# One subtraction on VectorE and one selection on GpSimd for a head pair's decay mask

### What does this kernel compute?

```python
cum = jnp.cumsum(a, axis=2)                      # per head, within a chunk
cumT = cum.transpose(0, 1, 3, 2)
diff = cumT[..., :, None] - cumT[..., None, :]   # [l, s]
mask = jnp.tril(jnp.ones((CHUNK, CHUNK), bool))
decay = jnp.where(mask, jnp.exp(jnp.where(mask, diff, 0.0)), 0.0)
scores = jnp.einsum('bclhg,bcshg->bchls', Cc, Bc) * decay * dtT[:, :, :, None, :]
Y_intra = jnp.einsum('bchls,bcshp->bclhp', scores, Xc)
```

### Which lines change?

The constant `mask` goes. VectorE subtracts over all eight squares with one operation, in which `cum` is broadcast along the 128 columns; it stands ahead of tile 4's three taps, which are no longer interleaved. GpSimd then writes -1e30 where l < s with one selection over all eight squares: between the moves of the next pair's tiles 0 and 1, or, in the last pair of a block, right after the copy of the state. The exponential waits for that selection.

```diff
@@ -91,7 +91,7 @@
         tabs = {n: sb(n, [P, H * NC]) for n in
                 ("u", "nu", "nab", "rel", "v", "d2", "rc", "s1", "sq", "po", "dt", "a", "cum", "e", "w", "ws", "dl")}
         cumT = sb("cumT", [H * NC, P])
-        ident, tri, sfx, ones, mask = (sb(n, [P, P]) for n in ("ident", "tri", "sfx", "ones", "mask"))
+        ident, tri, sfx, ones = (sb(n, [P, P]) for n in ("ident", "tri", "sfx", "ones"))
         cw = sb("cw", [P, XBC // P, CONV])
         cw3 = sb("cw3", [P, XBC // P])
         cb = sb("cb", [P, XBC // P])
@@ -120,7 +120,7 @@
             "const_in const_set dt_staged dt_cut_hi dt_cut_lo staged0 staged1 staged2 staged3 hi_cut lo_cut cw_set a_set neg_a "
             "x_in sumsq var rstd x_scaled xT_tr x_hi x_lo dt_full dt_chain v_exp tab_full tab_read tab_exp w_set "
             "cum_out cum_in tail_zero h_zero "
-            "pj_full evac head tail conv0 conv1 silu xT b0T b1T sc_full s_full y_full yi_full b_evac exp masked xs g h yst ysum hc0 "
+            "pj_full evac head tail conv0 conv1 silu xT b0T b1T sc_full s_full y_full yi_full b_evac exp less_cum masked xs g h yst ysum hc0 "
             "z_full z_silu gated gsq gvar grstd y_scaled yT_tr y_hi y_lo xres_in o_full ln_a ln_b ln_st ln_ag ln_v ln_r ln_out stored").split()}
 
         def hc_view(t):
@@ -253,19 +253,28 @@
 
         @block.gpsimd
         def _(pool):
-            for t, v in ((ident, 0.0), (tri, 1.0), (sfx, 1.0), (ones, 1.0), (mask, 0.0), (half, -0.5)):
+            for t, v in ((ident, 0.0), (tri, 1.0), (sfx, 1.0), (ones, 1.0), (half, -0.5)):
                 pool.memset(t[:, :], v).then_inc(S["const_set"], 1)
-            pool.wait_ge(S["const_set"], 6)
+            pool.wait_ge(S["const_set"], 5)
             for t, op, fill, base, step, mult in ((ident, ALU.not_equal, 1.0, 0, -1, 1),
                                                   (tri, ALU.is_ge, 0.0, 0, 1, -1),
-                                                  (sfx, ALU.is_gt, 0.0, 0, -1, 1),
-                                                  (mask, ALU.is_ge, FAR, 0, 1, -1)):
+                                                  (sfx, ALU.is_gt, 0.0, 0, -1, 1)):
                 pool.affine_select(out=t[:, :], in_=t[:, :], compare_op=op, fill=fill, base=base,
                                    pattern=[[step, P]], channel_multiplier=mult).then_inc(S["const_set"], 1)
 
-            def project(blk, j, par, before_last=None):
+            def mask_future(it):
+
+                diff = cumB[:, :, :].rearrange("p h (c l) -> p (h c) l", c=NC)
+                pool.wait_ge(S["less_cum"], it + 1)
+                pool.sem_inc(S["pool_held"], 1)
+                pool.affine_select(out=diff, in_=diff, compare_op=ALU.is_ge, fill=FAR, base=0,
+                                   pattern=[[0, 2 * NC], [1, P]], channel_multiplier=-1).then_inc(S["masked"], 1)
+
+            def project(blk, j, par, before_last=None, masked=None):
                 it = blk * PAIRS + j
                 for t in range(TILES):
+                    if t == 1 and masked is not None:
+                        mask_future(masked)
                     if t == TILES - 1 and before_last:
                         before_last()
                     g = it * TILES + t
@@ -292,10 +301,12 @@
                 pool.wait_ge(S["h"], it * 8)
                 pool.sem_inc(S["pool_held"], 1)
                 pool.tensor_copy(hc[:, 0, :], hst[:, bass.ds(j, 1), :].rearrange("p a b -> p (a b)")).then_inc(S["hc0"], 1)
+                if not more:
+                    mask_future(it)
                 if next_too:
                     input_power(blk + 1)
                 if more:
-                    project(blk, j + 1, 1 - par, add_y)
+                    project(blk, j + 1, 1 - par, add_y, it)
                 else:
                     add_y()
 
@@ -431,7 +442,7 @@
                 mm.then_inc(S["yi_full"], 1)
                 fill(4)
 
-            pe.wait_ge(S["const_set"], 10)
+            pe.wait_ge(S["const_set"], 8)
 
             def turn_input(blk):
 
@@ -663,7 +674,7 @@
                 silu(blk, j, par, TILES - 1)
                 if more:
                     evac(blk, j + 1, 1 - par, 1)
-                act.wait_ge(S["masked"], it * 8 + 8)
+                act.wait_ge(S["masked"], it + 1)
                 act.wait_ge(S["g"], it * 2)
                 act.activation(dec[:, :, :], cumB[:, :, :], ACT.Exp).then_inc(S["exp"], 1)
                 if more:
@@ -945,16 +956,11 @@
                     if dst is xD:
                         dve.wait_ge(S["ysum"], it)
                     dve.tensor_tensor(chp(dst), chp(tp[0]), by, ALU.mult).then_inc(S["xs"], 1)
-                conv(blk, j, par, TILES - 1, (0,))
-
                 dve.wait_ge(S["cum_in"], it * 16 + 16)
-                for h in range(2):
-                    for c in range(NC):
-                        if h == 0 and c in (1, 3):
-                            conv(blk, j, par, TILES - 1, ((c + 1) // 2,))
-                        part = cumB[:, h, c * P:(c + 1) * P]
-                        dve.scalar_tensor_tensor(out=part, in0=part, scalar=tabs["cum"][:, bass.ds(j * 2 * NC + h * NC + c, 1)],
-                                                 in1=mask[:, :], op0=ALU.subtract, op1=ALU.min).then_inc(S["masked"], 1)
+                diff = cumB[:, :, :].rearrange("p h (c l) -> p (h c) l", c=NC)
+                dve.tensor_tensor(diff, diff, tabs["cum"][:, bass.ds(j * 2 * NC, 2 * NC)].unsqueeze(2).broadcast_to([P, 2 * NC, P]),
+                                  ALU.subtract).then_inc(S["less_cum"], 1)
+                conv(blk, j, par, TILES - 1)
                 if more:
                     for t, k in ((0, 0), (0, 1), (1, 0), (0, 2), (1, 1)):
                         conv(blk, j + 1, 1 - par, t, (k,))
```

### What does the profiler show before the change?

How to read it: one execution, slowest core, us unless ns; L and a number is a source line. 1 busy time by engine, 2 the same in 40 slices (tenths; PEclk the granted TensorE clock), 3 DMA queues, 4 the chain that set the end, 5 groups by cost and what they waited for, 6 DMA issues and landing times. The chain is left out here.

```text
span 2839.7 us, 59139 instructions
## 1 busy us (share of the span) xinstructions
PE 2633.7 (93%) x18775; PEld 1742.1 (61%) x18836; DVE 2213.0 (78%) x4641; ACT 1725.4 (61%) x2330; POOL 927.2 (33%) x1153
## 2 busy tenths in 40 slices
PE   3999999999999999999999999938999999999974
PEld 1665666566566566566566566527667667666642
DVE  7886887887887787788688688644888878878875
ACT  6664665565566466466466466452777767767753
POOL 1221211221222222122122122102566656656654
PEclk7999999999999999999999999959999999999997
DMA  7000100100100100100100010070000000000000
GB/s 247 23 30 27 50 22 27 50 22 30 53 23 30 46 23 22 61 23 22 54 23 29 27 35 22 34 281 15 13 24 24 16 24 24 16 24 24 16 12 15
DMA packets 47540, 112.45 MB, mean 40 GB/s; under 512 B 5344, under 2 KB 5984, under 8 KB 46432
## 3 DMA queue, kind: packets, MB, share of 16 engines
q1 hardware_dynamic: 47328, 109.65, 11.3%
HBM read 92.60 MB, written 17.04 MB: 39 GB/s over the span
## 5 line engine op out<-in xcount | busy, mean ns | idle before, releaser
L722 DVE SCALAR_TENSOR_TENSOR m_xbc<-m_raw,m_cw,m_xbc 128x512 f32<-128x512 f32 x960 | 704.6, 748 | 125.3 <-ACT m_xbc L565 71.6
L152 PE MATMUL m_pj<-m_xhi,m_whi 128*128 128x512 f16 x1280 | 488.2, 381 | 16.4 <-DVE m_wlo L701 15.4
L152 PE MATMUL m_pj<-m_xlo,m_whi 128*128 128x512 f16 x1280 | 487.7, 381 | 0.0
L152 PE MATMUL m_pj<-m_xhi,m_wlo 128*128 128x512 f16 x1280 | 487.6, 381 | 0.0
L564 ACT ACTIVATE m_raw<-m_pj 128x512 f32<-128x512 f32 x320 | 191.3, 598 | 272.2 <-PE m_pj L152 271.7
L281 POOL COPY m_tails<-m_raw 128x3 f32 (+1 forms) x320 | 125.1, 391 | 634.2 <-ACT m_xbc L565 628.5
L571 ACT ACTIVATE m_xbc<-m_xbc 128x512 f32<-128x512 f32 x320 | 202.1, 632 | 177.4 <-DVE m_xbc L722 176.8
L565 ACT ACTIVATE m_xbc<-m_pj,m_cb,m_cw 128x512 f32<-128x512 f32 x320 | 247.9, 775 | 0.0
L152 PEld LDWEIGHTS m_pj<-m_xhi,m_whi 128*128 (+1 forms) x1280 | 132.1, 103 | 142.7 <-DVE m_wlo L701 15.8
L152 PEld LDWEIGHTS m_pj<-m_xhi,m_wlo 128*128 (+1 forms) x1280 | 125.8, 98 | 153.0 <-issue 3.3
L152 PEld LDWEIGHTS m_pj<-m_xlo,m_whi 128*128 (+1 forms) x1280 | 125.9, 98 | 125.8 <-issue 2.8
(11 more groups left out here) (266 smaller groups left out, 6320.5 us busy)
## 6 DMA issues: line engine op xcount, KB each, us to landing
m_cumB<-cums SPq DMA_DIRECT2D x64, 512.0 KB, 3.7
m_xin<-in_x SPq DMA_DIRECT2D x8, 1024.0 KB, 6.2
m_decG<-in_x SPq DMA_DIRECT2D x8, 1024.0 KB, 5.4
a_big<-x SPq DMA_DIRECT2D x32, 256.0 KB, 2.7
out<-a_ob SPq DMA_DIRECT2D x32, 256.0 KB, 2.0
m_ybuf<-in_winT SPq DMA_DIRECT2D x6, 1024.0 KB, 5.5
m_xbc<-in_winT SPq DMA_DIRECT2D x6, 1024.0 KB, 5.8
a_big<-in_w1T SPq DMA_DIRECT2D x2, 2048.0 KB, 20.1
```

The costliest lines, as they stand in the source:

```text
L152: mm = eng.matmul(out, a(k), b(k), start=(k == 0 and a is (xhi_ if swap else whi_) and b is (whi_ if swap else xhi_)), stop=(k == n - 1 an ...
L722: dve.scalar_tensor_tensor(out=acc, in0=raw[slot][:, k:k + T], scalar=cw[:, bass.ds(ch, 1), k], in1=acc, op0=ALU.mult, op1=ALU.add).then_i ...
```

### What were the times without the change?

| | |
|---|---|
| time, median of 3 runs | 2838.2 us (2837.46 to 2838.37) |
| span of the profiled execution | 2839.7 us |
| TensorE matmul busy over the span | 2633.7 us (93%) |
| VectorE busy | 2213.0 us (78%) |
| ScalarE busy | 1725.4 us (61%) |
| GpSimd busy | 927.2 us (33%) |
| L956 (the eight operations), x512 | 150.8 us busy, mean 347 ns |
| TensorE waiting in the mixer for a ScalarE tile (L571, L581, L565) | 21.3 us, 12 times |
| TensorE waiting in the mixer for VectorE (L947) | 3.7 us, 4 times |

### What happened to the run time?

Slower: a run takes 2.4% more time than it did.

| | before | after |
|---|---|---|
| time, median | 2838.28 us | 2906.35 us (2905.76 to 2908.17) |
| ratio | | 1.0238, 95% interval 1.0225 to 1.025 |
| span of the profiled execution | 2839.7 us | 2904.0 us |
| granted TensorE clock, mean | 0.967 | 0.971 |

A forecast was written before the change was run, and what follows sets the result against it. TensorE was taken to bound the head-pair loop at 21.4 us a pair, unchanged; only the edges of the eight blocks would pay, 1.5 us off in all, giving 2836.7 us, range 2827 to 2844 us.

The forecast's parts named there:

- with its SiLU held by other work anyway: Tile 4's convolution follows the whole subtraction, about half a microsecond later, its SiLU already held; steady pairs stay at 21.4 us.
- the selection being slowed beside VectorE: Strongest slower case: GpSimd's selection holds up tile heads and exponential, 0.25 us a pair, 2854 us; slower by over 0.2%: 0.12.
- the durations of the subtraction: VectorE's added 128x1024 subtraction, taken as two 128x512 tensor operations at 0.68 us, about 1.35 us per pair.
- of the selection: GpSimd's added selection of 1,024 columns per pair, 1.0 to 2.35 us, from a 128x128 selection and a memset.
- VectorE's own busy time does not bound the loop: In the head-pair loop VectorE is busy 35.26 of 42.8 us over two pairs, some 3.8 us slack per pair.
- the slack of the exponential: Exponential slips a few tenths at most; its products end at 309.6 us, matmuls read them at 312.25 us: 2.6 us slack.
- The forecast gain of 60 us on VectorE: VectorE drops eight operations (about 2.3 us), adds one subtraction: gains 1 us a pair over 64 pairs, off the path.

### Why was the prediction wrong?

The forecast was 2836.7 us, no change; the changed kernel took 2906.35 us against 2838.28 us.

**The main cause is when the last tap of tile 4's convolution ends.** That tap lets ScalarE apply SiLU to tile 4, and the score matmuls on TensorE wait for it. TensorE bounds this loop, so what they wait is lost: 51.8 us of waits at these matmuls, where none had been listed. With the three taps put back ahead of the subtraction, and the subtraction and GpSimd's selection kept, the kernel took 2845.22 us (ratio 1.0016 to the kernel before).

**The step that failed** was that tile 4's taps would come half a microsecond later "with its SiLU held by other work anyway", so that a steady pair would not change:

- The delay is 0.81 us, not 0.5 us. From the start of the first of these operations to the end of the last tap it was 320.91 to 323.77 us, 2.86 us, and is now 327.02 to 330.69 us, 3.67 us. The subtraction holds VectorE for 1.13 us ahead of the taps, and taking out the masks between them gave back only 0.32 us: the third tap started 2.11 us after the first and now starts 1.79 us after it. The taps now follow one another at 0.90 us, though one lasts 0.75 us and an independent operation starts 0.66 us after it: each tap needs the result of the one before, and the interleaved masks had filled those gaps.
- SiLU is held by other work in the one pair whose timeline the forecast had read, the first of its block, and not in a steady one:

```profile
299.91 0.75 DVE L722 SCALAR_TENSOR_TENSOR m_xbc<-m_raw,m_cw,m_xbc 128x512 f32<-128x512 f32 x1
...
302.03 0.60 ACT L662 ACTIVATE m_bn<-m_tp 128x512 f32<-128x512 f32 x1
...
302.50 0.64 ACT L571 ACTIVATE m_xbc<-m_xbc 128x512 f32<-128x512 f32 x1
```

In that first pair SiLU began 1.84 us after the last tap had ended. In 61 of the 64 pairs of the kernel before it began 0.03 to 0.06 us after it; the other three, this one among them, are first pairs of blocks. Behind SiLU there was little slack either: in the next pair it ended at 324.46 us and the score matmuls began at 324.85 us, 0.39 us later, and now they begin 0.05 us after it, so 0.34 us could be absorbed. The score matmuls themselves take 2.05 us behind such a wait instead of 1.95 us. A delay of 0.81 us, less 0.34 us, plus 0.10 us is 0.57 us, and the pair went from 21.30 to 21.84 us. With the selection left out (and so the mask), the exponential waiting for VectorE alone and the order of the changed kernel kept, the kernel took 2876.67 us against 2840.31 us: 36.4 us, over half of the loss.

**The other part is a collision the forecast looked for on the wrong engine.** It named the selection being slowed beside VectorE, delaying the copies of tile heads and the exponential. The selection was slowed (1.61 us instead of 1.09 us), which cost nothing: such a pair took 21.84 us with or without a selection. What cost was the reverse: in other pairs a tap of tile 4 took 1.55 us instead of 0.75 us, and the pair took 22.81 us, where without the selection it took 22.01 us. The selection's presence costs 2906.35 - 2876.67 = 29.7 us (the two come from sets in which the kernel before took 2838.28 and 2840.31 us, so this is good to about 2 us). Moving it behind the last tap, where it still collides but with a tap that nobody waits for, gave back 24.0 us of them (2882.37 us); the remaining 5.7 us fit the eight last pairs of the blocks, where it was not moved. The Trainium skill, page "SBUF — State Buffer", section "Who interferes with whom", says that a VectorE instruction with two SBUF inputs contends with a GpSimd instruction that reads SBUF, and that "Issue order, not op shape, decides who blocks." The trace agrees in the main. A tap reads two tiles in SBUF. In the 25 pairs in which the last tap led by 0.05 us or more it kept its 0.75 us and the selection took 1.30 to 1.65 us; in nine in which the selection led by 0.08 to 0.14 us it took 1.09 us and the tap 1.49 to 1.55 us. But in 14 pairs the recorded starts have the tap up to 0.02 us ahead, and it was the long one all the same (1.63 to 1.66 us).

**What held:** the durations of the subtraction (1.22 us for an estimate of 1.35 us) and of the selection (1.09 to 1.65 us, inside 1.0 to 2.35 us); that VectorE's own busy time does not bound the loop; and the slack of the exponential (in the pair from 331.40 us its products ended at 336.96 us and TensorE read them at 340.20 us). The forecast gain of 60 us on VectorE was not there: the masks' 150.8 us became a subtraction of 78.6 us, but the taps grew from 704.6 to 751.2 us, and VectorE's busy time over the whole run went from 2213.0 to 2215.6 us.

As a check on the chain, the kernel before with its eight masks in a row ahead of the taps, and no new work on GpSimd, took 2936.56 us. The masks hold VectorE for 2.10 us ahead of the taps, 0.97 us more than the subtraction, and a pair took 0.87 to 0.97 us more than with the subtraction there and no selection.

### What carries over to other kernels?

Before merging or reordering operations on an engine with slack, list every consumer of what that engine produces around the change and work out each one's slack, not only that of the operation edited; here the edited path had 2.6 us and its neighbour less than 0.4 us. Read that slack in a steady pair: a block's first pair showed 1.84 us where the steady ones had 0.03 to 0.06 us. Small operations between dependent ones can be free filling: put a merged operation behind the urgent chain, not ahead of it. When work moves to GpSimd, ask which VectorE instruction it will run beside and whether anyone waits for that one; the place of the operation matters more than its length.

### What did the runs show of the hardware?

- The selection over 128x1024 took 1.09 us when it started first and up to 1.65 us beside a tap; the tap took 0.75 us when first and up to 1.66 us otherwise. Neither shares its time evenly: the one that comes second pays.
- Copies of three columns on GpSimd, 0.19 us alone, took 0.97 us beside the 1.22 us subtraction of two SBUF inputs.
- In six of the eight blocks the collisions alternated over the first five pitches (21.84 and 22.81 us in turn), although each pair runs the same program; in the other two blocks these pitches were all about 22.75 us. A shift of 0.16 us between tap and selection is enough for it; why it alternates stays open.
